# The last tap of a short convolution on VectorE instead of TensorE, in a fused block of long convolution, feed-forward and selective scan

**Trace summary.** The page is one execution under the profiler, slowest core; times in us unless marked ns, Lnnn a source line. Parts: engine busy times, 40 slices in busy tenths (PEclk is TensorE's granted clock), DMA queues, the critical chain, the costliest instruction groups (busy, mean ns, idle before and its releaser), DMA issues.

```text
span 2886.9 us, 38421 instructions
## 1 busy us (share of the span) xinstructions
PE 2693.2 (93%) x13060; PEld 2058.8 (71%) x13060; DVE 2332.0 (81%) x2579; ACT 1531.5 (53%) x2392; POOL 1867.2 (65%) x1048
## 2 busy tenths in 40 slices
PE   6798999899989778899999999999999999999978
PEld 5677777777777645676776776767767767767756
DVE  6888888888888448888888888888888988888882
ACT  3112211221122257678677677687686786776851
POOL 3333333333333149888888888887888888888880
PEclk8899999999999889999999999999999999999989
DMA  4000000000000011021020210210210210201100
GB/s 130 8 15 30 15 15 15 29 15 15 15 29 8 30 74 66 1 82 49 34 75 15 74 67 15 82 67 15 81 67 16 81 66 16 82 29 53 67 8 15
DMA packets 58240, 120.12 MB, mean 42 GB/s; under 512 B 8018, under 2 KB 35668, under 8 KB 58068
## 3 DMA queue, kind: packets, MB, share of 16 engines
q1 hardware_dynamic: 57268, 116.85, 11.3%
q10 hardware_dynamic: 800, 1.08, 0.1%
HBM read 100.62 MB, written 17.30 MB: 41 GB/s over the span
## 4 chain that ended last, share of the span: by engine, by line
PE 57%; issue 22%; DVE 9%; POOL 8%; ACT 3%; DMA 0%; DVEq 0%; POOLq 0%; ACTq 0%; SPq 0%
PE py L789 12%; PE pm L926 8%; PE pm L905 6%; PE pm L954 6%; DVE state L1687 5%; PE pm L1051 4%; POOL prod L1412 4%; PE pm L1021 4%; PE pm L991 4%; PE pm L1073 3%; PE pm L961 2%; POOL x_res L1421 1%; POOL drive L1453 1%; PE pc L679 1%; PE pf L750 1%
## 5 line engine op out<-in xcount | busy, mean ns | idle before, releaser
L1453 POOL TENSOR_TENSOR drive<-b_all,du 128x1024 f32<-128x1024 f32 x512 | 1233.6, 2429 | 150.2 <-DVE state L1687 148.0
L1687 DVE TENSOR_TENSOR_SCAN state<-pd,drive 128x1024 f32<-128x1024 f32 x512 | 1154.6, 2279 | 207.9 <-ACT pd L1248 138.8
L1248 ACT ACTIVATE pd<-delta,a_neg 128x511 f32<-128x511 f32 x1024 | 661.6, 684 | 139.4 <-DVE state L1687 137.1
L789 PEld LDWEIGHTS py<-ident,state 128*128 128x128 f32 x4096 | 475.0, 143 | 155.6 <-issue 79.7
L789 PE MATMUL py<-ident,state 128*128 128x128 f32 x4096 | 528.2, 278 | 51.8 <-DVE state L1687 41.9
L1412 POOL TENSOR_TENSOR prod<-prod 128x512 f32<-128x512 f32 x128 | 236.1, 1869 | 458.9 <-DVE prod L1606 458.9
L1207 ACT COPY quarters_in<-pc 128x512 f32<-128x512 f32 x64 | 37.5, 586 | 411.3 <-PE pc L658 411.3
L954 PE MATMUL pm<-xh,w_dt 128*128 128x512 f32 x512 | 231.6, 596 | 1.8 <-ACT xh L1277 1.8
L926 PE MATMUL pm<-m_hidden,tap_diag 128*128 128x512 f32 x512 | 227.6, 592 | 0.0
L1216 ACT ACTIVATE gated<-pf 128x512 f32<-128x512 f32 x96 | 57.5, 599 | 225.0 <-PE pf L707 164.0
L1606 DVE TENSOR_TENSOR prod<-quarters_in,spec 128x1024 f32<-128x1024 f32 x128 | 176.6, 1421 | 0.0
(11 more groups left out here) (165 smaller groups left out, 4820.4 us busy)
## 6 DMA issues: line engine op xcount, KB each, us to landing
b_all<-b_mid SPq DMA_DIRECT2D x128, 512.0 KB, 7.3
x_in<-in_L_attn_a_x SPq DMA_DIRECT2D x16, 512.0 KB, 4.0
x_mid<-x_res SPq DMA_DIRECT2D x16, 512.0 KB, 2.8
m_norm<-x_mid SPq DMA_DIRECT2D x16, 512.0 KB, 3.9
x_back<-x_mid SPq DMA_DIRECT2D x16, 512.0 KB, 3.8
out_x<-x_back SPq DMA_DIRECT2D x16, 512.0 KB, 2.9
tap_diag<-in_L_attn_a_filter_time ACTq DMA_DIRECT2D x1, 1024.0 KB, 6.6
hidden<-in_L_attn_b_W_in SPq DMA_DIRECT2D x1, 1024.0 KB, 4.9
```

What stands on the lines that cost most here:

```text
L789: mm = nc.tensor.matmul(ps_y[:, t * P:(t + 1) * P], state[u % STATES][:, j, t * P:(t + 1) * P], ident[:], start=(g == 0 and j == 0 and t = ...
L1248: e = nc.scalar.activation(decay[u % 2][:, j, 1:], delta[:, k, 1:], ACT.Exp, scale=a_neg[:, k, n:n + 1])
L1453: nc.gpsimd.tensor_tensor(drive[u % DRIVES][:], b_all[:, g * GN:(g + 1) * GN, :], du[:, k, :].unsqueeze(1).to_broadcast([P, GN, L]), ALU.m ...
L1687: nc.vector.tensor_tensor_scan(state[u % STATES][:].rearrange("p g n -> p (g n)"), decay[u % 2][:].rearrange("p g n -> p (g n)"), drive[u ...
```

**Timings so far.**

| | before |
|---|---|
| time, median of 3 | 2888.37 us (2887.46 to 2888.58) |
| time of the profiled execution | 2888.66 us |
| its span | 2886.9 us |
| PE busy | 2693.2 us, 93% |
| PE weight loads | 2058.8 us, 71% |
| DVE busy | 2332.0 us, 81% |
| ACT busy | 1531.5 us, 53% |
| POOL busy | 1867.2 us, 65% |
| mean granted TensorE clock | 0.97 of full speed |

**Reference program.**

```python
xz = x @ W_in + b_in
xh, z = jnp.split(xz, 2, axis=-1)                 # 512 channels each
xc = jnp.transpose(xh, (0, 2, 1))
xc = lax.conv_general_dilated(xc, conv_w, window_strides=(1,), padding=[(3, 0)],
                              feature_group_count=512, ...)     # 4 taps per channel
xc = xc + conv_b[None, :, None]
xh = silu(jnp.transpose(xc, (0, 2, 1)))
Bmat = (xh @ W_x + b_x)[..., 16:]
delta = softplus(xh @ W_dt + b_dt)
# scan over positions: h = exp(delta * A) * h + delta * Bmat * xh   (16 states per channel)
y = h.sum(-1) + xh * D
y = y * silu(z)
return y @ W_out + b_out
```

**Modification.** The fourth matmul of each block goes. Its place takes one scalar_tensor_tensor on DVE, which multiplies the unmoved input by the last tap's column, adds the PSUM bank of the other three and writes `xh`. ACT's eviction goes with it; the bias moves into the silu, which is now issued per block, and the first step matmuls wait per block. Only three of four diagonal matrices are made. Many slots of the second stage move by one to three units.

```diff
-FRONT_ACT = dict(..., put_conv=(44, 44, 44, 47), silu=55, ...)
+FRONT_ACT = dict(..., silu=55, ...)
-FRONT_DVE = dict(moment0=1, shift0=1, pads=18, split0=11, lost=(75, 76, 78), delta=(78, 82))
-PE_AT = dict(turn0=-28, in_=(-26, -25, -25, -24, -23, -23, -23, -22), conv=(-21, -21, -19, -17), step=(-14, -11, -7, -2), b=-9,
-             z=(10, 19, 28, 36), out=(38, 38, 38, 41), turn1=46, gate=(49, 50, 55, 55, 56, 56), up=(57, 59, 59, 60, 62, 62),
+FRONT_DVE = dict(moment0=1, pads=18, split0=11, lost=(75, 76, 78), delta=(78, 82), conv=(44, 44, 44, 47))
+PE_AT = dict(turn0=-27, in_=(-26, -25, -25, -24, -23, -23, -23, -22), conv=(-21, -20, -19, -17), step=(-14, -11, -7, -2), b=-9,
+             z=(10, 20, 28, 36), out=(38, 38, 38, 41), turn1=47, gate=(50, 50, 55, 55, 56, 56), up=(57, 59, 59, 60, 62, 62),
              down=(63, 63, 65, 66))
-ACT_AT = dict(apply0=-26, turned0=-26, put_in=(-22, -22, -22, -22, -21, -21, -19, -19), put_conv=(-16, -16, -15, -12), silu=-12,
-              pre=(-9, -8, -2, 1), b=-5, exp=(-9, -5, -2, 2), log=(-7, -4, -1, 4), copy=(9, 19, 26, 33), apply1=46, turned1=50,
-              gate=(53, 53, 58, 58, 60, 60), silu_g=61, onep=(-9, -5, -1, 4))
-POOL_AT = dict(scale0=-27, fix=(-6, -3, 1, 7), du=(-1, -1, 12, 20), scale1=46, gate_y=(15, 25, 32, 39))
-DVE_AT = dict(moment0=-29, shift0=-22, pads=-26, delta=(-6, -3, 1, 8), skip=(13, 21, 30, 38), residual=(39, 39, 40, 43), moment1=43,
-              shift1=45, hidden=(61, 62, 62, 62, 63, 63), residual4=(66, 66, 68, 69), lost=(-9, -5, -2, 3), split=(-26, 51))
+ACT_AT = dict(apply0=-26, turned0=-26, put_in=(-23, -22, -22, -21, -20, -19, -18, -18), silu=-12, pre=(-9, -8, -2, 1), b=-5,
+              exp=(-9, -5, -2, 2), log=(-7, -4, -1, 5), copy=(9, 19, 26, 34), apply1=48, turned1=50, gate=(53, 53, 58, 58, 60, 60),
+              silu_g=61, onep=(-9, -5, -1, 4))
+POOL_AT = dict(scale0=-27, fix=(-6, -3, 0, 6), du=(-2, -2, 15, 22), scale1=47, gate_y=(17, 27, 32, 39))
+DVE_AT = dict(moment0=-29, pads=-25, delta=(-6, -3, 0, 9), skip=(13, 21, 30, 38), residual=(39, 39, 40, 43), moment1=44,
+              hidden=(61, 62, 62, 62, 64, 64), residual4=(66, 66, 68, 69), lost=(-9, -5, -2, 3), split=(-26, 50),
+              conv=(-17, -17, -16, -13))
...
-                    for j in range(TAPS):
-                        mm = nc.tensor.matmul(ps[conv_bank[k]][:], tap_diag[:, k, j, :], xh_pad[:, k, j:j + L], start=(j == 0), stop=(j == TAPS - 1))
+                    for j in range(TAPS - 1):
+                        mm = nc.tensor.matmul(ps[conv_bank[k]][:], tap_diag[:, k, j, :], xh_pad[:, k, j:j + L], start=(j == 0), stop=(j == TAPS - 2))
...
-                    if m == 0:
-                        pe.wait_ge(xh_ready, b + 1)
                     for k in range(KI):
+                        if m == 0:
+                            pe.wait_ge(xh_ready, b * KI + k + 1)
...
-                def put_conv(b, p, m):
-                    act.wait_ge(conv_done, b * KI + m + 1)
-                    nc.scalar.activation(xh[p][:, m, :], ps[conv_bank[m]][:], ACT.Identity, bias=conv_b[:, m:m + 1]).then_inc(conv_put, 1)
...
-                    act.wait_ge(conv_put, b * KI + KI)
-                    nc.scalar.activation(xh[p][:], xh[p][:], ACT.Silu).then_inc(xh_ready, 1)
+                    for m in range(KI):
+                        act.wait_ge(conv_put, b * KI + m + 1)
+                        nc.scalar.activation(xh[p][:, m, :], xh[p][:, m, :], ACT.Silu, bias=conv_b[:, m:m + 1]).then_inc(xh_ready, 1)
...
+                def last_tap(b, p, m):
+                    dve.wait_ge(conv_done, b * KI + m + 1)
+                    nc.vector.scalar_tensor_tensor(xh[p][:, m, :], xh_pad[:, m, TAPS - 1:], conv_w[:, m, TAPS - 1:TAPS], ps[conv_bank[m]][:],
+                                                   ALU.mult, ALU.add).then_inc(conv_put, 1)
```

More of the change, by code:

```diff
@@ L65 @@
 FRONT_PE = dict(turn0=18, in_=(19, 27, 35, 38, 38, 43, 43, 43), conv=(43, 48, 49, 53), step=(56, 79, 82, 88), b=79)
-FRONT_ACT = dict(apply0=14, turned0=14, put_in=(22, 27, 35, 36, 37, 41, 44, 44), put_conv=(44, 44, 44, 47), silu=55, pre=(57, 74, 79),
-                 b=78, exp=(57, 78, 79), onep=(64, 78, 80), log=(78, 79, 80))
+FRONT_ACT = dict(apply0=14, turned0=14, put_in=(22, 27, 35, 36, 37, 41, 44, 44), silu=55, pre=(57, 74, 79), b=78, exp=(57, 78, 79),
+                 onep=(64, 78, 80), log=(78, 79, 80))
@@ L379, in second_stage_prepared @@
                 eng.wait_ge(b_out_loaded, 16)
-                eng.wait_ge(s_taps, KI * TAPS)
+                eng.wait_ge(s_taps, KI * (TAPS - 1))
                 eng.wait_ge(w_in_low, 1)
@@ L1335, in part @@
                             put_in(b, p, m)
-                    for m in range(KI):
-                        if s == ACT_AT["put_conv"][m]:
-                            put_conv(b, p, m)
                     if s == ACT_AT["turned1"]:
@@ L1369, in front @@
                             put_in(0, 0, m)
-                    for m, v in enumerate(FRONT_ACT["put_conv"]):
-                        if s == v:
-                            put_conv(0, 0, m)
                     if s == FRONT_ACT["silu"]:
@@ L1757, in part @@
                     for k in range(KI):
+                        if s == DVE_AT["conv"][k]:
+                            last_tap(b, p, k)
                         if s == DVE_AT["lost"][k]:
@@ L1775, in front @@
                         split(0, 0)
+                    for m, v in enumerate(FRONT_DVE["conv"]):
+                        if s == v:
+                            last_tap(0, 0, m)
                     for k, v in enumerate(FRONT_DVE["lost"]):
```

**Forecast.** The prediction took TensorE (PE) to set the pace of the second stage's steady part, busy 404 of 408 us. From 2888.4 us it took 53 us for removed taps and added 9 us taken back: 2844 us, range 2832 to 2864.

**Effect.** Faster: a run takes 1.3% less time than it did.

The kernel after takes 2849.89 us (median; 2849.41 to 2850.45) against 2888.47 us before: 38.6 us less, ratio 0.9867 with a 95% interval of 0.9850 to 0.9884. The forecast was 2844 us, range 2832 to 2864.

What follows compares the result with a forecast made beforehand.

Steps and rivals of the forecast that it cites:

- What leaves PE: Second stage, convolution on PE: one tap of four goes, 120 matmul instructions of 0.445 us over 15 sequences, 53 us saved.
- Sequence 0's taps: Convolution of sequence 0, ahead of the steady stage, PE 83% and POOL 90% busy: its removed taps counted as no saving.
- What is taken back: Steady second stage: late scans, PE's weight loads and the convolution bank's wait for DVE return about 0.6 us a sequence, 9 us.
- the three reasons that the forecast gave: Second stage: late scans with DVE at 90%, PE's weight loads, the convolution bank's wait for DVE; together 9 us.
- Why it is taken back: Second stage: four taps add 2.9 us a sequence to DVE, then 90% busy; late scans start to hold up summing matmuls.
- ACT doesn't bind: Steady second stage: ACT, busy 292 of 408 us, loses four 0.684 us evictions a sequence, one silu becomes four; no limit.
- The slots are neutral: Second stage's new slots: no effect on time, since with PE full order matters little as long as nothing waits.
- its 44 us net for the taps: Second stage: 53 us saved by the removed taps on PE, less 9 us taken back.
- The other side: DVE's queue: 64 taps, each 0.73 us plus some 0.9 us wait ahead of a scan, 104 us, giving 2935 us; slower 0.04.

**Why the prediction held, and where its steps were wrong.**

The main cause of the gain: PE (TensorE) sets the pace of the second stage, and a quarter of the convolution's matmuls left it. Three steps lead from the kernel before to the kernel after, with a run at each. The new slots alone, with the old code, cost 15 us (2903.2 us). With the last tap's matmuls then left out and the silus issued per block, the kernel took 2868.7 us, 34.5 us less. With the evictions of the convolution then taken off ACT and the tap put on DVE, it took 2849.9 us, another 18.8 us less. How much arrives depends on the order of the queues: the new code took 2881.0 us in the old slots, 2859.0 us with only the fourth block's tap issued one unit earlier on DVE, and 2849.9 us in the new slots.

**What leaves PE: 53 us over 15 sequences. Right.** The forecast took 0.445 us for each of eight matmul instructions a sequence, 3.56 us. In the timelines a block of eight (kernel before, at 1771.80 us) lasts 3.60 us and one of six (kernel after, at 2184.79 us) 2.74 us, so an instruction adds 0.43 us: 3.4 us a sequence, 52 us over 15. PE's whole busy time fell by 3.8 us a sequence, but 0.7 of it is the layer norm's transposes, which got shorter with the new slots also where all four taps stayed on PE.

**Sequence 0's taps: nothing. Wrong, by 3.6 us.** The forecast counted them at nothing and gave the busy shares of 1100 to 1200 us as the reason. Sequence 0's convolution runs from 1008.8 to about 1028 us, ahead of that stretch. The first scan starts at 1056 to 1057 us with four taps on PE (two kernels), at 1052.6 to 1054.2 us with three (five kernels) and at 1050.0 us with two, so these matmuls come off the time as well. The kernel after won 3.6 us there.

**What is taken back: 9 us. Mis-sized.** Between the first and the last scan the kernel won 35.9 us, so 17 of the forecast 53 us were lost. PE's idle time rose from 0.9 to 2.3 us a sequence. Of the three reasons that the forecast gave, the wait for the bank that DVE reads took 11.4 us in 1,400 with the new code in the old slots and nothing in the kernel after; for PE's weight loads no run singles out a cost; the third is DVE's load.

**Why it is taken back: DVE at 90%, scans late by its load. Wrong.** In 1,400 us PE's summing matmuls waited for scans 1.4 us in the kernel before (DVE busy 85%), 24.4 us in the kernel after (89%), 19.8 us with the old code in the new slots (84%), and 1.6 us with the new code in the old slots and the fourth tap one unit earlier (89%). The waits go with the new slots and not with DVE's load. Those at units 5 and 6 of a sequence, 1.0 to 1.1 us, are the same in all four kernels that have the new slots and three or four taps on PE; in the old slots PE waits there 0.6 us for ACT's layer norm. The one at unit 21, 0.9 us, comes from ACT: two table loads and the silus, 7.0 us, stand ahead of the decays. With only the 1.9 us silu of z cut from this block, and DVE as busy as in the change, it is gone and the kernel took 2834.3 us, 15.6 us less.

**ACT doesn't bind, as it is busy 292 of 408 us. Wrong.** Its share said nothing of its order. In the kernel before an eviction of the convolution waited up to 3.3 us at the head of ACT's queue for PE, with the decays behind it. With three taps on PE and the new slots, but the eviction on ACT and no tap on DVE, the kernel took 2868.7 us; with the eviction gone and the tap on DVE, 2849.9 us. So in these slots 19 us come from taking the evictions, their work and their wait, out of ACT's queue, at the price of 0.735 us of DVE work a block. These slots have the evictions one unit earlier than the kernel before; what three taps take with the evictions in their old units was not tried. (The Trainium skill, TensorE: Matmul & The Clock Gate, section "Architectural detail: the array is 16× 32×32, not 1× 128×128", says "ACT/DVE are strict FIFO"; the traces agree: no decay passed a waiting eviction.)

**The slots are neutral, as PE is full. Wrong, and the largest error.** The new slots are worth 31 us with the new code and cost 15 us with the old. The forecast's reason, that order matters little as long as nothing waits, skips the question: with the new code in the old slots the last tap stood behind a scan on DVE, ACT waited 1.63 us for it in the midst of its silus, and DVE idled 5.25 us ahead of the next scan in place of 3.50. Moving that one tap gave 22 of the 31 us.

That the total came within 6 us is in part luck. Along the three steps above the forecast left out 15 us that the slots cost and 19 us that came from ACT's evictions, and these two nearly cancel; what is left is that its 44 us net for the taps stand against 34.5 measured.

**The other side: each tap waits on DVE ahead of a scan, 2935 us. Rightly held unlikely.** The 52 taps in 1,400 us waited 10.0 us in all for their matmuls, 0.19 us each against the 0.9 us assumed.

What stays open: the steady stretch is a loop over two sequences, and in the kernel after PE waits 0.7 us for the feed-forward's `m_hidden` of DVE five times in 1,400 us, in every second sequence. No run changed this. Nor did a run take the single new slots apart, so it is open which of them makes PE wait at units 5 and 6.

**What to carry to other kernels.**

Moving work off the engine that sets the pace pays in full only if the results that its neighbours wait for come as early as their queues ask: price the move together with its place, not each alone. An engine that is busy 74% of the time can still set the time when a short instruction waits at the head of its queue with urgent ones behind it; look at its idle time ahead of each group, and ask who stands behind. A wait that the profile names after one engine can belong to another: count that engine's instructions up to the wait, and one run that shortens a single instruction settles it.

**What the hardware showed beyond this.**

A second tap taken from PE brought 15.4 us, where its matmuls are worth 52 us (120 times 0.43 us): DVE runs without a gap through the units of the convolution then, and PE's idle time rises to 4.1 us a sequence. DVE's busy share in the steady stretch was 90% at that point, against 89% in the change, so the share doesn't tell the two apart. A tap from PSUM on DVE took 0.735 us, like the skip's 0.727 us, though its other input starts three elements into the row. The silus of four blocks, one instruction each, took 2.57 us where one instruction over all four took 1.92.
